# The first half of expert 0's slots settled, gathered and computed ahead of the last group's routing

## The diff under test

The first 384 slots of expert 0 are filled with first choices alone, so once the first seven groups hold enough of them, these slots don't depend on the last group. The change works out their indices inside the last group's attention: that group's units take the projection, norm, logits, counts and table of group 6 one to three units earlier; then `turn_round` converts expert 0's part of the table, `shift_second` and `index_early` join the second choices known so far, and the rows are gathered as soon as the last unit's GpSimd work allows. The slots behind 384 get last-group tokens only through `index_late`. TensorE transposes, expands and multiplies the first three tiles where the filler matmuls stood; the half-by-half expansion uses four banks rather than two. The weights of expert 0 are split into high and low parts during the last two units, in part on GpSimd, and ScalarE rather than VectorE makes the high part of the early activations. After the second gather only the second half of expert 0 is left.

```diff
+            def clear_slots():
+
+                pool.wait_ge(s_h2, GROUPS - 3)
+                for i in range(2):
+                    pool.memset(xg[i][:, :, :], 0.0).then_inc(s_zeros, 1)
+                pool.iota(steps[:, :, :], pattern=[[XR, XT], [1, XR]], base=0, channel_multiplier=-1,
+                          allow_small_or_imprecise_dtypes=True).then_inc(s_steps, 1)
+                pool.memset(least, float(HEAD)).then_inc(s_steps, 1)
+                pool.wait_ge(s_zeros, 3)
+                pool.memset(xg[0][:, :, D:D + 1].bitcast(I32), FAR).then_inc(s_blank, 1)
...
+            def fetch_first(h):
+
+                top = TOKENS if h else SETTLED
+                for t in range(h * XT // 2, (h + 1) * XT // 2):
+                    n = SIZES[t]
+                    pool.indirect_dma_start(xg[0][0:n, t, :], None, x2_dram[0:top],
+                                            bass.IndirectOffsetOnAxis(ap=found_ix[0][0:n, t:t + 1].bitcast(U32), axis=0),
+                                            bounds_check=top - 1, oob_is_err=False).then_inc(s_xg[0][h], 16)
...
                 stage_b(g)
             spread(Step(GROUPS), -2)
-            pool.wait_ge(s_h2, GROUPS - 3)
-            for i in range(2):
-                pool.memset(xg[i][:, :, :], 0.0).then_inc(s_zeros, 1)
-            pool.wait_ge(s_zeros, 3)
-            pool.memset(xg[0][:, :, D:D + 1].bitcast(I32), FAR).then_inc(s_blank, 1)
+            for q in range(2):
+                low_fc(q)
+            pool.wait_ge(s_blank, 1)
+            pool.wait_ge(s_early_ix, 1)
+            pool.wait_ge(s_sent, 16 * (GROUPS - 1))
+            fetch_first(0)
+            for q in range(4):
+                low_pj(q)
             root_last()
...
-            fetch(Step(0), 0)
+            pool.wait_ge(s_found_ix, 1)
+            fetch_first(1)
...
-                if g >= 1 and u == 6:
+                if g >= 1 and u == 6 and not tail:
                     put_gap(Step(g), -1)
+                if m == ALL - 2:
+                    split_fc(Step(0), 0, 2)
+                    split_fc(Step(0), 0, 3)
+                if m == ALL - 1:
+                    for q in range(4):
+                        split_pj(Step(0), q)
...
             put_ctx(Step(GROUPS - 1), UNITS - 1)
             put_y(Step(GROUPS), -1)
+            put_first(0)
             take_rows()
...
-                act.activation(act_f[f % 2][:, a:b], pair[f % 2][:, 0, 0:b - a], ACT.Gelu).then_inc(s_half_gelu, 1)
-
-            put_first(0)
-            for f in range(EARLY):
+                act.activation(act_f[f % 2][:, a:b], h_banks[f % 4][:, 0:b - a], ACT.Gelu).then_inc(s_half_gelu, 1)
+                act.wait_ge(s_half_gelu, f + 1)
+                act.activation(act_hi[:, f, a:b], act_f[f % 2][:, a:b], ACT.Copy).then_inc(s_half_hi, 1)
+
+            for f in range(KF):
                 first_gelu(f)
             put_first(1)
...
+            def turn_round():
+
+                first = slice(0, TOPK * NEXP, NEXP)
+                dve.wait_ge(s_place, PLACED * (GROUPS - 1))
+                dve.wait_ge(s_steps, 2)
+                dve.tensor_scalar(one_hot[:, :, :], steps[:, :, :], carry[:, 0:1], None, ALU.is_equal).then_inc(s_one_hot, 1)
+                dve.tensor_scalar(allowed[:, 0, :], place_of[:, 0, XT // 2:], carry[:, 0:1], None, ALU.is_ge).then_inc(s_allowed, 1)
+                dve.scalar_tensor_tensor(carry[:, NEXP:NEXP + 1], carry[:, NEXP:NEXP + 1], carry[:, 0:1], least, ALU.add, ALU.max)\
...
+                add_table(Step(GROUPS), -2)
+                bank, nth = USE[("table", GROUPS - 2, 0)]
+                dve.wait_ge(s_free[bank], nth)
+                dve.scalar_tensor_tensor(known, table[:, first, 0, :], 128.0, table[:, first, 1, :], ALU.mult, ALU.add)\
+                    .then_inc(s_known, 1)
+                dve.wait_ge(s_known, 1)
+                dve.memset(table[:, first, :, :], 0.0).then_inc(s_blank_first, 1)
+
+            def index_early():
+
+                bank, nth = USE[("shift", 0, 0)]
+                dve.wait_ge(s_full[bank], nth)
+                dve.scalar_tensor_tensor(found_ix[0][:, 0:XT // 2], known[:, 0, 0:XT // 2], float(FAR),
+                                         shared[bank][0:XR, 0:XT // 2], ALU.add, ALU.add).then_inc(s_early_ix, 1)
+                dve.tensor_copy(behind, shared[bank][0:XR, XT // 2:XT]).then_inc(s_behind, 1)
+                dve.wait_ge(s_early_ix, 1)
+                dve.wait_ge(s_behind, 1)
+                dve.sem_inc(s_free[bank], 1)
+
+            def settle():
+
+                dve.tensor_scalar(allowed[:, 1, :], place_of[:, 0, XT // 2:], carry[:, 0:1], None, ALU.is_le).then_inc(s_allowed, 1)
+                dve.wait_ge(s_allowed, 2)
+                dve.tensor_tensor(joined, behind, allowed[:, 1, :], ALU.mult).then_inc(s_settled, 1)
+                dve.wait_ge(s_settled, 1)
+                dve.scalar_tensor_tensor(settled, known[:, 0, XT // 2:], float(FAR), joined, ALU.add, ALU.add).then_inc(s_settled, 1)
+
+            def index_late():
+
+                first = slice(0, TOPK * NEXP, NEXP)
+                dve.scalar_tensor_tensor(added, table[:, first, 0, XT // 2:], 128.0, table[:, first, 1, XT // 2:], ALU.mult, ALU.add)\
+                    .then_inc(s_added_first, 1)
+                dve.wait_ge(s_added_first, 1)
+                dve.tensor_tensor(added, added, allowed, ALU.mult).then_inc(s_added_first, 1)
+                dve.wait_ge(s_added_first, 2)
+                dve.tensor_tensor(joined, added[:, 0, :], added[:, 1, :], ALU.add).then_inc(s_added_first, 1)
+                dve.wait_ge(s_added_first, 3)
+                dve.wait_ge(s_settled, 2)
+                dve.tensor_tensor(found_ix[0][:, XT // 2:], joined, settled, ALU.add).then_inc(s_found_ix, 1)
...
-                if u == 5 and before:
+                if u == (5 if more else 3) and before:
                     put_logits(st, -1)
                     pick(st, -1, 0)
-                if u == (6 if more else 5) and before:
+                if u == (6 if more else 3) and before:
                     pick(st, -1, 1)
-                if u == 7 and before and not more:
+                if u == 4 and not more:
                     take_counts(st, -1)
                     put_place(st, -1)
                     put_row(st, -1)
+                if u == 5 and not more:
+                    turn_round()
+                if u == 6 and not more:
+                    index_early()
+                if u == 7 and not more:
+                    low_fc(Step(0), 0, 2)
+                    low_fc(Step(0), 0, 3)
...
             last = Step(GROUPS)
             low_ctx(Step(GROUPS - 1), UNITS - 1)
-            add_table(last, -2)
+            low_first(0)
             norm_last()
...
+            settle()
+            first_act(0)
+            first_act(1)
+            dve.wait_ge(s_blank_first, 1)
             add_table(last, -1)
             bank, nth = USE[("table", GROUPS - 1, 0)]
             dve.wait_ge(s_free[bank], nth)
+            index_late()
 
             dve.scalar_tensor_tensor(token[:, :, :], table[:, :, 0, :], 128.0, table[:, :, 1, :], ALU.mult, ALU.add)\
...
+                first = st.i == 0 and st.k is None
+                if first:
+                    for t in range(XT // 2):
+                        put_y(t)
+                    low_first(1)
+                w = slice(*HALVES[1]) if first else slice(0, CAP)
...
                         .then_inc(s_act_lo, 1)
-                    if f < 4:
+                    if f < 4 and not first:
...
+            def shift_second():
+
+                pe.wait_ge(s_one_hot, 1)
+                pe.wait_ge(s_known, 1)
+                bank = free(Step(0), "shift", 0, 0)
+                for d in range(XT):
+                    done = pe.matmul(shared[bank][0:XR, d:XT], one_hot[:, d, :], known[:, 1, 0:XT - d],
+                                     start=(d == 0), stop=(d == XT - 1))
+                done.then_inc(s_full[bank], 1)
+
+            def turn_first(h):
+
+                pe.wait_ge(s_xg[0][h], 16 * XT // 2)
+                if h:
+                    pe.wait_ge(s_half_gelu, KF)
+                else:
+                    pe.wait_ge(s_val, ALL)
+                for c in range(KD):
+                    if h:
+                        pe.wait_ge(s_xe_lo, c + 1)
+                    for t in range(XT // 2):
+                        done = pe.transpose((vt_ps, ct_ps)[c][:, t * XR:(t + 1) * XR],
+                                            xg[0][:, 3 * h + t, c * 128:(c + 1) * 128], ident[:, :])
+                    done.then_inc(s_xe, 1)
...
             project_last(range(UNITS - 1, UNITS))
-            tabulate(last, -2)
-            spare(4)
+            turn_first(0)
             turn_y(last, -1)
             logit(last, -1, "proj", yT, wg_mid)
-            spare(18)
+            pe.wait_ge(s_fc_lo, 4)
+            pe.wait_ge(s_xe_lo, KD)
+            for f in range(EARLY):
```

(138 more changed lines are left out.)

150 lines of the change are left out of this document (60 added, 90 removed).

## The program it belongs to

```python
h = h + attn(layernorm(h))                        # 16 heads of 64, softmax over the queries
x2 = layernorm(h)
logits = x2 @ w_g                                 # 8 experts
top_v, top_i = top_k(logits, 2)
# slots of an expert: first choices of all tokens in token order, then second choices
exp_rank = cumsum(one_hot(top_i).transpose(1, 0, 2).reshape(2 * T, 8), axis=0) - 1
keep = exp_rank < cap                             # cap = 690
exp_batches = einsum('tec,td->ecd', slot_mask, x2)
y = gelu(exp_batches @ c_fc) @ c_proj             # 256 -> 1024 -> 256, for each expert
h = h + weights_of_slots @ y
```

## Where the time went without the edit

| | before |
|---|---|
| median of three runs | 695.81 us (695.80 to 696.43) |
| span of the profiled execution | 694.8 us |
| TensorE (PE) busy | 676.0 us, 97% |
| VectorE (DVE) busy | 506.9 us, 73% |
| ScalarE (ACT) busy | 306.9 us, 44% |
| GpSimd (POOL) busy | 236.4 us, 34% |
| chain that ended last, PE's share | 76% |

### Its profile

One profiled execution on the slowest core, in us unless ns is written; L12 is line 12 of the kernel. 1 busy time (PEld: TensorE's weight loads), 2 busy tenths in 40 slices (PEclk: granted clock), 3 DMA queues, 4 the chain that ended last, 5 costly groups with the idle time before them and its releaser, 6 DMA issues.

```text
span 694.8 us, 16901 instructions
## 1 busy us (share of the span) xinstructions
PE 676.0 (97%) x6607; PEld 642.2 (92%) x6607; DVE 506.9 (73%) x1165; ACT 306.9 (44%) x679; POOL 236.4 (34%) x295
## 2 busy tenths in 40 slices
PE   8999999999999999999999999999999999999994
PEld 6878899999999999989999989999999999999994
DVE  6978877888988889878878765766657574747561
ACT  4554554545445454454544334444434342525230
POOL 5664010120401204011030362654545355453513
PEclk9999999999999999999999999999999999999998
DMA  8931000000000000000000412444354444343202
GB/s 253 279 95 30 2 1 18 7 17 15 19 17 4 18 17 19 18 3 17 18 19 19 127 54 93 107 104 116 82 141 90 106 103 92 99 86 97 30 8 22
DMA packets 33531, 42.82 MB, mean 62 GB/s; under 512 B 7522, under 2 KB 27124, under 8 KB 33467
## 3 DMA queue, kind: packets, MB, share of 16 engines
q1 hardware_dynamic: 20171, 27.85, 13.0%
q0 software_dynamic: 11120, 11.44, 9.4%
q10 hardware_dynamic: 2176, 2.64, 1.3%
HBM read 32.76 MB, written 10.25 MB: 62 GB/s over the span
## 4 chain that ended last, share of the span: by engine, by line
PE 76%; DVE 13%; issue 3%; SPq 2%; ACT 2%; DMA 1%; POOL 0%; POOLq 0%; ACTq 0%; DVEq 0%
PE pair L1563 12%; PE pair L1564 11%; PE pair L1565 11%; PE lone L1563 8%; PE lone L1565 7%; PE lone L1564 7%; PE pair L1681 4%; PE ct_ps L1691 4%; PE vt_ps L1668 3%; PE lone L1910 2%; PE pair L1734 2%; DVE vals L1163 2%; DVE zsum L1153 2%; DVE top L1144 2%; SPq L444 2%
## 5 line engine op out<-in xcount | busy, mean ns | idle before, releaser
L799 POOL DMA_INDIRECT out<-yrow,held x48 | 75.5, 1572 | 99.7 <-DVE yrow L1524 91.5
L1563 PE MATMUL pair<-xe_hi,fc_hi 128*128 128x384 f32 (+1 forms) x256 | 82.6, 323 | 0.8 <-issue 0.6
L1564 PE MATMUL pair<-xe_lo,fc_hi 128*128 128x384 f32 (+1 forms) x256 | 82.4, 322 | 0.0
L1565 PE MATMUL pair<-xe_hi,fc_lo 128*128 128x384 f32 (+1 forms) x256 | 82.3, 322 | 0.0
L1030 ACT ACTIVATE act_f<-pair 128x384 f32<-128x384 f32 (+1 forms) x120 | 48.7, 455 | 73.1 <-PE pair L1565 61.0
L863 ACT ACTIVATE expo<-expo 69x552 f32<-69x552 f32 x64 | 42.5, 664 | 56.3 <-DVE expo L1147 55.5
L778 POOL DMA_INDIRECT held<-token_rows,found_ix x48 | 54.3, 1132 | 33.4 <-issue 12.2
L849 ACT ACTIVATE qkv<-lone,bq_sb 128x276 f32<-128x276 f32 x95 | 46.1, 485 | 36.4 <-PE lone L1565 36.1
L849 ACT ACTIVATE qkv<-pair,bq_sb 128x276 f32<-128x276 f32 x97 | 47.1, 485 | 33.4 <-PE pair L1565 32.9
L1563 PE MATMUL pair<-xT_hi,wq_hi 128*128 128x276 f32 x194 | 59.9, 309 | 0.0
L1563 PE MATMUL lone<-xT_hi,wq_hi 128*128 128x276 f32 x190 | 58.5, 308 | 0.4 <-DVE z_row L1090 0.4
(11 more groups left out here) (269 smaller groups left out, 2003.5 us busy)
## 6 DMA issues: line engine op xcount, KB each, us to landing
raw_fc<-c_fc SPq DMA_DIRECT2D x8, 1024.0 KB, 5.8
raw_pj<-c_proj SPq DMA_DIRECT2D x8, 1024.0 KB, 5.9
raw<-w_qkv SPq DMA_DIRECT2D x6, 512.0 KB, 9.9
out<-h SPq DMA_DIRECT2D x8, 276.0 KB
token_rows<-sent POOLq DMA_DIRECT2D x7, 285.7 KB, 7.0
raw<-patches SPq DMA_DIRECT2D x3, 384.0 KB, 5.0
raw<-patches ACTq DMA_DIRECT2D x3, 384.0 KB, 7.2
raw<-w_l ACTq DMA_DIRECT2D x1, 1024.0 KB, 7.7
```

What stands on the lines that cost most here:

```text
L799: pool.indirect_dma_start(out, bass.IndirectOffsetOnAxis(ap=xg[p][0:n, t, D:D + 1].bitcast(U32), axis=0), yrow[p][0:n, t, :], None, bounds ...
L1563: pe.matmul(dst, l_hi, r_hi, start=(first and n == 0), stop=False)
L1564: pe.matmul(dst, l_hi, r_lo, start=False, stop=False)
L1565: done = pe.matmul(dst, l_lo, r_hi, start=False, stop=(last and n == len(terms) - 1))
```

## Timing with the edit

Faster: a run takes 0.55% less time than it did.

The change took the median from 696.14 us (7 runs, 695.40 to 698.11) to 691.97 us (7 runs, 690.04 to 695.63): a ratio of 0.9945, 95% interval 0.9926 to 0.9964, so 4.2 us faster where 13.5 had been forecast. The profiled execution has a span of 693.1 us; PE is busy for 668.2 us (96%), VectorE for 505.6, ScalarE for 310.9, GpSimd for 245.5.

A forecast was written before the change was run, and what follows sets the result against it. Latency bounds the path around the change, TensorE the later experts. Expert 0 ends near 442 instead of 457.8, saving 15.5 us, less 2 for stalls: 695.8 - 13.5 = 682.3 us, between 677.5 and 688.5; faster 0.94.

The forecast's parts named there:

- the last group's units: Last group's attention, where table, counts and picks are squeezed together and VectorE gets more work: stalls estimated at 2 us.
- waits of TensorE in several units: Group 6's advanced routing stalls TensorE and delays the early gather, holding back last routing by over 16 us: about 698; slower 0.04.
- what is saved behind the gather: From gathered rows to expert 1's first expansion: 36.9 us becomes 19, as expert 0's first half moves into the filler.
- tail of activations: Expert 0's second half, behind its 48 expansion matmuls of about 7 us: some 1.2 us of activation.
- the last tiles: Expert 0's last three tiles with expert 1's transposes, ahead of expert 1's first expansion: 9 us.
- what starts the second half: Expert 0's second half starts when its three gathers land, near 423 us, after the last-group wait.
- The routing chain itself: Last group's norm and routing lose about 2 us, as ScalarE's and VectorE's early high and low parts stand ahead.

## Afterwards

### Why the forecast of 13.5 us came out as 4.2 us

The main cause: to have the first half of expert 0's slots settled early, the change squeezes group 6's projection, norm, logits, counts and table into fewer of the last group's units, and there TensorE, which was never idle in that stretch before, waits for VectorE and ScalarE. That order alone, put into the kernel before, made it 5.1 us slower (701.04 against 695.94 us), where the forecast had taken off 2. The rest of the loss is the shift of the second choices, TensorE's own queue ahead of the second half, a longer tail behind it, and, in some executions, the clock. The changed kernel was profiled twice, in a longer execution (span 693.1 us) and in a shorter one (688.1 us). The forecast had named waits of TensorE in several units as the way to a slower kernel, but only for a loss of over 16 us.

- **Right: what is saved behind the gather.** The forecast said that the first half's expansion and three tile products leave the path behind the gathered rows, 36.9 us becoming 19. Measured, TensorE needed 36.8 us from those rows to expert 1 before and 21.4 to 21.5 after, so 15.3 us came back. The forecast of 19 was 2.4 us short, by a longer tail of activations (TensorE waits 1.9 us for VectorE, against 1.2 forecast) and the half clock behind that wait, which draws the last tiles out to 10.5 us from 9; in a run that left out five of the shift's six products and had no half clock there, the whole took 20.5 us, with a further wait of 0.6 us for VectorE's low part of expert 1's rows.

- **Wrong in size: the last group's units.** The forecast took off 2 us for stalls there, an estimate with no row behind it. It measured 5.1 us for the order by itself, of which 3.8 us are five waits that can be read one by one: 0.6 us for the biased projection (yT), 0.9 for the residual, 1.3 for the normed rows, 0.5 for their transposes, 0.5 at the table. The last one's releaser the profile doesn't show. The trace before could have shown a part of it: VectorE was busy for 9.69 of the 10 us from 370 to 380, where the normed rows are waited for; but from 360 to 370, where the first two waits stand, it was busy for only 4.69. What follows a waiting step on TensorE came later with it: with the order alone, attention ended 4.4 us later, and the five waits are 3.8 us of that.

- **Missing from the sum: the shift.** Six small products of one-hot rows, which move expert 0's second choices behind its first, stand in TensorE's program in the last group's seventh unit and were not priced at all. They took 1.43 us, and with one of the six left 0.32. That kernel took 688.41 us, where the changed kernel's medians were 691.97 and 690.24; of this difference 1.1 us is the products, and the rest goes with fewer stretches at half clock, which the shift is not shown to cause.

- **Wrong in kind: what starts the second half.** The forecast let the second half start when its rows land, near 423 us or 22.8 us behind attention. In fact it started 24.0 to 24.7 us behind attention, when TensorE had worked off the first half and eight filler matmuls, whose results nobody reads. In the changed kernel that is 24.7 us, so this step cost 1.9 us more than forecast. The first half depends on the routing after all: ScalarE converts the last group's rows first and loads the Gelu table (1.28 us), and TensorE waits 1.5 us for the first activation. ScalarE also has only two activation buffers, which VectorE frees behind the last group's counts and places; it waited 1.7 us for the first of them. TensorE showed no wait from that in the changed kernel, where the half clock drew out its work there, and one of 0.8 us in the runs with filler matmuls put into TensorE's waits or with one shifted product instead of six. Cutting 21 matmuls of 0.12 us out of that queue let the second half start 2.5 us earlier and brought the kernel that had these fillers and one shifted product from 688.95 to 686.52 us. TensorE took up those rows, without a wait, 3.3 us after the third gather was issued; with the same 3.3 us the changed kernel's rows, issued by 429.45, were there by 432.8 (an estimate), 2 us before they were taken up at 434.88. The routing chain itself lost 1.4 us of the 2 that were forecast: with attention ending at 410.17 the gathers started at 425.12, 14.95 us later, where it had been 13.57 before.

- **Not foreseen: the clock.** The granted clock, 1.00 from 100 to 480 us before, fell to half for 3 to 4 us at four places from the last group on in the longer execution: after TensorE's waits around 376 to 380 us, after the shift, and after waits of 1.5 and 1.9 us behind attention. The Trainium skill, "TensorE: Matmul & The Clock Gate", Part 1, names two states of the clock gate, 1.2 and 2.4 GHz; the traces agree, with 0.50 and 1.00 as the only values that last. A stretch costs a little less than half its length where TensorE is the limit: matmuls of 276 columns came every 0.23 us at 0.50 and every 0.13 us at 1.00. The two behind attention were in both profiles of the changed kernel, the two within attention in one of them. Its executions range from 689.1 to 695.6 us, and the longer ones had the lower mean clock. With fillers in the waits the clock stayed at 1.00 from 350 to 470 us, the executions drew together (689.84 to 691.10), and the median hardly moved, since the fillers themselves ended attention later. That the waits and the shift cause the stretches is likely and not shown. With the order alone the same five waits stood at a clock of 1.00 throughout; with one shifted product the two stretches behind attention were gone though TensorE waited 1.5 and 1.7 us there; and one stretch of the longer execution stood at 84 to 88 us, far ahead of anything that the change moved on TensorE.

Laid out for an execution without half clock in attention (the changed kernel's second profile, span 688.1 us): attention ends 5.0 us later, the second half starts another 4.0 us later than the first did, and 15.3 us are saved behind it: 6.3 us gained at expert 1, all of which reaches the end. In the first profile the same sum is 10.0, 4.0 and 15.4: 1.4 us gained.

Counted from the last group's first matmul, the terms separate. To the end of attention it was 46.5 us before, 51.4 with the order alone, and 52.5 and 55.4 in the two profiles of the changed kernel. So the order cost 4.8 us, the rest of the change, the shift above all, 1.2 us, and the two stretches at half clock 2.9 us; what else lies between the ends of attention arose before the last group. Against the forecast, which put expert 1 at 442 us and took off 2 more, the second profile lost 4.0 us in the last group (6.0 where 2 were taken off), 1.9 at the start of the second half and 2.5 behind it, and began the last group 1.0 us earlier: 7.4 us, from 444 to 451.4. (From 457.8 to 442 it is 15.8 us, where the forecast has 15.5.)

What stays open: whether the order can be eased without losing the early gather was not tried. What decides whether a given execution has a stretch at half clock was not found.

### To carry to other kernels

When work is pulled ahead of a step that fed it leisurely, price the order before the work: list the steps that now come sooner after the step that feeds them, on an engine that has no idle time, and charge each wait to that engine. An idle stretch filled with work needs the same care as a full one: what fills it has its own dependencies, and once it lasts longer than the wait it was hidden under, it is the new path. A median between two groups of executions calls for a second profile before its parts are counted, and each part is counted from a point that the change doesn't reach.

### What the runs showed of the hardware

The clock fell behind waits of 0.5 to 1.9 us with small matmuls around them, and behind the shift, where TensorE's records show 1.43 us of work with no wait at all; and the same program had these two stretches within attention or had not, from one execution to the next. The same waits also stood with no stretch behind them: five of 0.5 to 1.3 us with the order alone, and those of 1.5 and 1.7 us behind attention with one shifted product.

An operation of VectorE on 128 x 3 numbers took 1.03 us, where its neighbours of that size took 0.16 and 0.22. VectorE's and GpSimd's lines from the timeline of the changed kernel:

```profile
419.92 0.22 DVE L1477 TENSOR_SCALAR kept<-place_of,carry 128x3 f32<-128x3 f32 x1
420.01 1.17 POOL L729 TENSOR_TENSOR in_spot<-chosen,tile_id 92x576 bf16<-92x576 f32 x1
420.17 1.03 DVE L1479 TENSOR_TENSOR kept<-kept 128x3 f32<-128x3 f32 x1
...
421.24 0.16 DVE L1481 SCALAR_TENSOR_TENSOR kept<-kept 128x3 f32<-128x3 f32 x1
```

It ended when GpSimd's operation ended, 421.20 against 421.18. The Trainium skill, "SBUF — State Buffer", section "SBUF: two separate sides", says that VectorE and GpSimd share a pair of ports as an exclusive lock: a VectorE operation with two SBUF inputs and a GpSimd operation that reads SBUF block each other, and whichever starts first keeps the ports to its end. The trace agrees: GpSimd's operation began 0.16 us earlier, and VectorE's took 1.03 us for 0.2 us of work. It stands ahead of the operation that frees the first activation buffer. TensorE showed no wait for that buffer in the changed kernel's profiles, so that this lock delayed the second half is not shown.
